# Moving the next tile's layer-norm statistics into the up-projection of a feed-forward layer

### What does this kernel compute?

```python
x = x + attn_a(layernorm(x), ...)      # 16 heads of 64
x = x + ffn(layernorm(x), w1, b1, w2, b2)
x = x + attn_b(layernorm(x), ...)
x = x + ffn(layernorm(x), w1, b1, w2, b2)   # the same weights again

def layernorm(x, eps=1e-5):
    m = mean(x, axis=-1); v = var(x, axis=-1)
    return (x - m) / sqrt(v + eps)
def ffn(x, w1, b1, w2, b2):            # 1024 -> 4096 -> 1024
    return gelu(x @ w1 + b1) @ w2 + b2
```

### What was edited?

The function now returns three parts. `stats` runs ahead of block 16 of the up-projection, `bcast` ahead of block 28, `apply_chunk` as before. The sum over X is made from a bfloat16 copy, which VectorE writes into two alternating buffers, in place of float32 matmuls on X itself.

```diff
-        def emit_ln_ffn(ts, dst, dst_off, xsq_off):
+        def emit_ln_ffn(ts, dst, dst_off, xb_off, xsq_off):
...
+            def stats():
+                p.wait(nc.tensor, "dve")
+                p.wait(nc.scalar, "dve")
+                mmd = {}
+                for c in range(NCH):
...
+                    if c >= 2:
+                        p.wait(nc.vector, "te", mmd[c - 2])
+                        p.wait(nc.scalar, "te", mmd[c - 2])
+                    v = vop("tensor_copy", xb, X[:, tcol(c):tcol(c) + QW])
+                    sq = sop("activation", xsq, X[:, tcol(c):tcol(c) + QW],
+                             AF.Square)
+                    p.wait(nc.tensor, "dve", v)
+                    nc.tensor.matmul(PS_C[0:1, 0:512], ones_b[:, 0:1], xb,
+                                     start=(c == 0), stop=(c == NCH - 1))
-                nc.tensor.matmul(PS_C[0:1, 0:512], ones_f[:, 0:1],
-                                 X[:, tcol(c):tcol(c) + QW],
-                                 start=(c == 0), stop=(c == NCH - 1))
+                    p.wait(nc.tensor, "act", sq)
+                    mmd[c] = p.inc(
+                        nc.tensor.matmul(PS_C[0:1, 512:1024], ones_b[:, 0:1],
+                                         xsq, start=(c == 0),
+                                         stop=(c == NCH - 1)),
+                        "te", 1)
...
+                state["a"] = sop("activation", VARV, VARV, AF.Exp, scale=-0.5)
+
+            def bcast():
+                p.wait(nc.tensor, "act", state["a"])
+                p.wait(nc.tensor, "dve")
+                nc.tensor.matmul(PS_C[:, 0:512], ones_f[0:1, :], MEAN,
+                                 start=True, stop=True)
+                state["t"] = p.inc(
+                    nc.tensor.matmul(PS_C[:, 512:1024], ones_f[0:1, :], VARV,
+                                     start=True, stop=True), "te", 1)
...
+                ln_next = None
+                if ts + 1 < NTS:
+                    hoff_n = (lambda pn: (lambda c: pn * 4096 + c * 512))((ts + 1) % 2)
+                    ln_next = emit_ln_ffn(ts + 1, BIG2, hoff_n, OF_XB, OF_XSQ)
                 for uc in range(NUC):
+                    if ln_next is not None:
+                        if uc == 16:
+                            ln_next[0]()
+                        elif uc == 28:
+                            ln_next[1]()
...
-                    apply_chunk = emit_ln_ffn(ts + 1, BIG2, hoff_n, OF_XSQ)
```

More of the change, by code:

```diff
@@ new lines, in emit_ln_ffn @@
+            state = {}
+            def stats():
[3 more added lines that the diff above has]
+                for c in range(NCH):
+                    xb = POOL[:, xb_off + (c % 2) * 512:
+                              xb_off + (c % 2) * 512 + 512]
+                    xsq = POOL[:, xsq_off + (c % 2) * 512:
+                               xsq_off + (c % 2) * 512 + 512]
+                    if c >= 2:
[13 more added lines that the diff above has]
+                        "te", 1)
+                p.wait(nc.vector, "te", mmd[NCH - 1])
+                vop("tensor_scalar_mul", MEAN, PS_C[0:1, 0:512], 1.0 / D)
+                vop("tensor_mul", VARV, MEAN, MEAN)
+                v = vop("scalar_tensor_tensor", VARV, PS_C[0:1, 512:1024],
+                        1.0 / D, VARV, ALU.mult, ALU.subtract)
+                p.wait(nc.scalar, "dve", v)
+                sop("activation", VARV, VARV, AF.Ln, bias=epsb[0:1, 0:1])
+                state["a"] = sop("activation", VARV, VARV, AF.Exp, scale=-0.5)
@@ L612, in apply_chunk @@
+            def bcast():
[6 more added lines that the diff above has]
+                                     start=True, stop=True), "te", 1)
             def apply_chunk(c):
                 if c == 0:
-                    p.wait(nc.vector, "te", t)
+                    p.wait(nc.vector, "te", state["t"])
@@ L617, in apply_chunk @@
                     TSC, PS_C[:, 512:1024])
-            return apply_chunk
+            return stats, bcast, apply_chunk
         def emit_ffn():
@@ L676, in emit_ffn @@
                                               bias=b_b1(uc))
-                apply_chunk = None
                 if ts + 1 < NTS:
@@ L680, in emit_ffn @@
                     load_w1(ts + 1, 1)
-                    hoff_n = (lambda pn: (lambda c: pn * 4096 + c * 512))((ts + 1) % 2)
-                    apply_chunk = emit_ln_ffn(ts + 1, BIG2, hoff_n, OF_XSQ)
                 obanks = [(PS_A, 512), (PS_B, 512), (PS_D, 0)]
@@ L705, in emit_ffn @@
                     obank_ev[fo % 3] = ev[fo]
-                    if apply_chunk is not None:
-                        apply_chunk(fo)
-                if apply_chunk is not None:
+                    if ln_next is not None:
+                        ln_next[2](fo)
+                if ln_next is not None:
                     ln_dve_next[0] = p.cnt["dve"]
```

### Where does the old version spend its time?

One profiled execution on the slowest core, in us unless ns is written; L12 is line 12 of the kernel. 1 busy time (PEld: TensorE's weight loads), 2 busy tenths in 40 slices (PEclk: granted clock), 3 DMA queues, 4 the chain that ended last, 5 costly groups with the idle time before them and its releaser, 6 DMA issues.

```text
span 3473.4 us, 33643 instructions; the slowest of 8 cores (3448.4 to 3473.4 us)
## 1 busy us (share of the span) xinstructions
PE 2659.6 (77%) x10712; PEld 921.3 (27%) x10712; DVE 1100.7 (32%) x1522; ACT 1605.3 (46%) x1800; POOL 64.3 (2%) x122
## 2 busy tenths in 40 slices
PE   4557878687862898898847778787878756889886
PEld 1111222122220343333313322222222212334333
DVE  3543444344533010120243334453444340201110
ACT  2248988798900312212213259893989302131220
POOL 0000000000000000000000000000000000000000
PEclk9657999799986999999968889998999888999998
DMA  3000000000017514413011110001000047151342
GB/s 110 0 1 7 5 4 4 3 4 4 5 20 116 102 25 73 70 28 73 1 18 24 17 23 4 4 5 26 5 4 5 12 73 131 24 97 29 69 73 97
DMA packets 32805, 120.99 MB, mean 35 GB/s; under 512 B 7552, under 2 KB 11648, under 8 KB 22400
## 3 DMA queue, kind: packets, MB, share of 16 engines
q0 software_dynamic: 20832, 97.53, 16.4%
q1 hardware_dynamic: 11808, 21.32, 2.0%
HBM read 203.50 MB, written 8.39 MB: 61 GB/s over the span
## 4 chain that ended last, share of the span: by engine, by line
PE 51%; ACT 20%; DVE 12%; DMA 8%; issue 5%; another core or an unknown queue 3%; DVEq 0%; SPq 0%; ACTq 0%; POOLq 0%; POOL 0%
ACT POOL L461 17%; DMA POOL<-w_h 6%; PE PS_A L694 5%; PE PS_B L694 5%; PE PS_A L664 5%; PE PS_B L664 4%; PE PS_D L694 3%; PE PS_A L400 3%; PE PS_C L476 3%; DVE SCR L138 3%; DVE sstat L138 2%; PE PS_D L476 2%; DVE PF L138 2%; PE PS_A L867 2%
## 5 line engine op out<-in xcount | busy, mean ns | idle before, releaser
L461 ACT ACTIVATE POOL<-PS_A,ebias 128x1024 bf16<-128x1024 f32 x512 | 571.3, 1116 | 103.5 <-PE PS_C L480 41.0
L461 ACT ACTIVATE POOL<-PS_B,ebias 128x1024 bf16<-128x1024 f32 x512 | 571.3, 1116 | 24.9 <-PE PS_C L480 8.5
L664 PE MATMUL PS_A<-BIG,POOL 128*128 128x512 bf16 x1024 | 254.2, 393 | 174.7 <-DMA POOL<-w_h 154.6
L142 ACT ACT_TABLE_LOAD x16 | 20.5, 1283 | 568.1 <-PE PS_A L664 506.5
L400 PE MATMUL PS_A<-BIG,POOL 64*128 64x512 bf16 x512 | 197.0, 385 | 99.3 <-ACT POOL L461 97.0
L664 PE MATMUL PS_B<-BIG,POOL 128*128 128x512 bf16 x1024 | 248.1, 386 | 0.0
L400 PE MATMUL PS_B<-BIG,POOL 64*128 64x512 bf16 x512 | 196.9, 385 | 60.8 <-ACT POOL L461 59.2
L476 PE MATMUL PS_C<-POOL 128*65 128x512 bf16 x512 | 213.3, 417 | 30.0 <-DVE SCR L138 30.0
L138 DVE RECIPROCAL PF<-SCR 33x512 f32<-33x512 f32 x64 | 214.1, 3345 | 68.8 <-DMA SCR<-PF 68.8
L476 PE MATMUL PS_D<-POOL 128*65 128x512 bf16 x512 | 208.3, 407 | 6.3 <-ACT POOL L461 6.3
L405 PE MATMUL PS_B<-BIG,POOL 64*128 64x512 bf16 x512 | 202.1, 395 | 0.0
(11 more groups left out here) (154 smaller groups left out, 3160.8 us busy)
## 6 DMA issues: line engine op xcount, KB each, us to landing
POOL<-w_h POOLq DMA_DIRECT2D x64, 1024.0 KB, 8.6
POOL<-w_h POOLq DMA_DIRECT2D x2, 8192.0 KB, 58.3
X<-xT SPq DMA_DIRECT2D x8, 1024.0 KB, 22.7
yT<-X SPq DMA_DIRECT2D x8, 1024.0 KB, 12.2
BIG<-POOL SPq DMA_DIRECT2D x64, 64.0 KB, 1.9
POOL<-wqkv_kv POOLq DMA_DIRECT2D x16, 256.0 KB, 4.4
POOL<-wqkv_q POOLq DMA_DIRECT2D x16, 256.0 KB, 3.7
POOL<-fco_h POOLq DMA_DIRECT2D x8, 256.0 KB, 3.6
```

Of the source, the lines that this page charges most:

```text
L142: return p.inc(getattr(nc.scalar, name)(*a, **k), "act", 1)
L461: nc.scalar.activation(psb, PSx[:, :], AF.Exp, bias=ebias[:, c:c + 1], scale=0.125),
L664: tt = nc.tensor.matmul(PSx[:, ucoff:ucoff + 512], wg[:, dc * 512 + j * 128: dc * 512 + j * 128 + 128], BIG2[:, hoff(dc):hoff(dc) + 512], ...
```

### What were the times without the change?

| what | value |
|---|---|
| measured time, median of 2 runs | 3495.93 us (3472.45 to 3519.42) |
| profiled execution, its own time | 3474.42 us |
| its span, slowest core | 3473.4 us (cores 3448.4 to 3473.4) |
| TensorE busy | 2659.6 us, 77% of the span |
| ScalarE busy | 1605.3 us, 46% |
| VectorE busy | 1100.7 us, 32% |
| DMA | 120.99 MB, mean 35 GB/s |

### What did the forecast say?

TensorE was taken to set the pace in the FFN. Per boundary 17.7 + 1.5 - 6.2 = 13 us, six times 78 us, took 3474 us to about 3396 us, 2.2% less; range 3365 to 3438 us.

### Did it help?

The edit saved 2.6% of the run time.

The changed kernel takes 0.9741 of the time before, 95% interval [0.9711, 0.9771]: 2.6% faster. Its profiled execution took 3393.88 us with a span of 3392.8 us, where before had 3474.42 us and 3473.4 us; these two alone give 0.9768. The forecast was 3396 us, 2.2% less; the runs took 3390.82 to 3398.69 us. (In part of the executions of either kernel the cores of a die run at a lowered clock; the ratio and all times here leave those out.)

A forecast was written before the change was run, and what follows sets the result against it.

The forecast's parts named there:

- the boundary loses 17.7 us: Between up- and down-projection: 18.79 us shrink to the last tile's 1.08 us, so 17.7 us leave, six times.
- 1.5 us of the slow first down-projection matmuls: First 32 down-projection matmuls: 9.72 us behind the norm, 7.07 us without it; 1.5 us counted as gained.
- The statistics' stall: Inside the up-projection: eight squares at 0.7 us follow the 16th Gelu, about 1.7 us of lead; TensorE stalls 7.3 us.
- the broadcast at 2 us: Inside the up-projection: the broadcast costs about 2 us where TensorE is warm, from 1.09 us for half of it.
- the wait for the Gelu behind the table loads: Up-projection: table loads of 1.28 us come between Gelus; four PSUM banks, 6.9 us of matmuls, leave 0.5 us.
- three weight waits of 1.7 us: Up-projection: two weight waits behind the statistics and one behind the broadcast vanish, 1.7 us on average, 5.1 us.
- the 1.5 us added for a clock that falls in the stall: Up-projection: 1.5 us added to the net 4.7 us coming back, for a clock falling in the stall.
- the net return of 6.2 us per tile: Time coming back inside the up-projection: net 4.7 us plus 1.5 us for the clock.
- the sum of 13 us per tile: Gain per boundary: 17.7 + 1.5 - 6.2 = 13 us, six times 78 us.
- The other side that was named: Chunk exchange 1.2 us, weight waits shifted, cold broadcast 3.7 us: some 4 us per boundary, 3450 us; within 2% had 0.40.

### Why was the prediction right, and where two of its terms were off?

Main cause, shown: the norm's serial part (statistics on TensorE and ScalarE, three row operations on VectorE, a table load, Ln, Exp, then the broadcast on TensorE) no longer stands still in front of TensorE. It took 18.8 us between up- and down-projection and now leaves 1.1 us there, six times; 6.6 us per tile come back in the up-projection. What makes it pay is the distance between statistics and broadcast. With both moved ahead of block 16, side by side, the kernel took 0.9959 of the time before, where the changed kernel would be at about 0.979 of those same runs (an estimate from 3393.88 us against their mean of 3468.4), because TensorE again waited 5.55 us for Exp and ran its broadcast and the matmuls behind it at a lowered clock.

- That the boundary loses 17.7 us was right: 17.7 measured. It could be read from the last tile, which had no norm at that place.
- That 1.5 us of the slow first down-projection matmuls are gained was close: 1.8 us (8.9 to 7.1). The forecast had read 2.65 us from its rows and gave no reason for counting less.
- The statistics' stall was put at 7.3 us and is 7.06; the broadcast at 2 us and is 1.91; the wait for the Gelu behind the table loads at 0.5 us and is 0.49. The squares' pace on ScalarE, a lead of one Gelu and one square, and the four PSUM banks gave these.
- Mis-sized: that three weight waits of 1.7 us, 5.1 us per tile, vanish. The three do vanish, but they are not equal. On the slowest core the wait at block 16 was 2.37 us in the mean of the six tiles, those at blocks 20 and 28, which came only in part of the tiles, 0.36 and 0.62 us: 3.35 us in all, of which 0.15 us is left. All weight waits of the six tiles, without the layers' first loads, fell from 50.1 us (28 waits) to 28.8 us (14), 3.55 us per tile, and by 3.0 us in the mean of the eight cores. With half of the weight loads left out of both kernels, which all but ends the waits, the change was worth 55.5 us in the layers instead of 76.4, and the up-projection grew by 10.3 us per tile instead of 6.4 (means of the eight cores).
- Also mis-sized: the 1.5 us added for a clock that falls in the stall. The granted clock is 1.00 in the stall and behind it. TensorE keeps working in it, 5.32 us of 7.00.
- These two errors have opposite signs, so the net return of 6.2 us per tile came close to the measured 6.6, and the sum of 13 us per tile to 12.9. That closeness is luck. With the measured terms, 7.06 + 1.91 + 0.49 - 3.55, 5.9 us come back; what the other 0.7 us are is open.
- The other side that was named (an exchange of 1.2 us a chunk, weight waits only shifted, a slow broadcast of 3.7 us: 3450 us) did not come about: a chunk takes 0.72 us, the broadcast 1.91 us, and of the 18 us of waits that went in six tiles the two last tiles gave back 2.4 us (means of the eight cores).

The cheaper sum, which the forecast didn't price by itself, is the small part. Put in alone at the old place it moved the kernel by nothing that can be measured (0.9999, interval [0.9960, 1.0037]); the new place with the float32 sum gave 0.9814, where both together would be at about 0.979. In the new place it saves about 11 us in the layers, because there the stall runs at ScalarE's 0.72 us a chunk instead of TensorE's 1.07.

### What carries over to other kernels?

A serial chain of work through several engines is best split where it changes engines, and its halves put so far apart in the in-order stream of the busy engine that the other engines' part is over before the second half comes up; moving it as a whole gained about a sixth of it here (11.6 of 76.4 us in the layers, mean of the eight cores). Only distances of none and of 12 blocks were tried; from the end of the statistics to the end of Exp 5.4 us passed (1166.11 to 1171.48), some three blocks of 1.73 us. A passage without the work, such as the last tile here, prices the boundary before anything is built. Waits for weights fill part of the moved work, but count the waits that are there, at the places that the work will cover, rather than take a mean.

### What did the runs show of the hardware?

- TensorE's granted clock was 1.00 through the statistics and fell in the idle stretch behind them. With statistics and broadcast together ahead of block 16, in order: the statistics (matmuls in 5.40 us of 7.10), the idle stretch (0.70 in the mean), the broadcast (0.50) and the next eight matmuls (0.52); then two of the weight loads among those eight:

```profile
1160.10:1167.20 7.10, 5.40 (x16) 1.19 (x15) 2.56 (x6) 5.72 (x9) 0.53 (x1) 1.00 0.72 128
1167.20:1172.70 5.50, 0.00 (x0) 0.00 (x0) 2.04 (x3) 2.63 (x3) 0.00 (x0) 0.70 0.22 46
1172.70:1176.40 3.70, 3.67 (x4) 1.16 (x4) 0.00 (x0) 0.00 (x0) 0.00 (x0) 0.50 0.02 4
1176.40:1179.80 3.40, 3.40 (x10) 1.25 (x10) 0.00 (x0) 0.00 (x0) 0.00 (x0) 0.52 0.00 0
...
1177.24 0.15 PEld L685 LDWEIGHTS PS_A<-BIG,POOL 128*128 128x128 bf16 x1 [0.28 <-issue]
1177.67 0.15 PEld L685 LDWEIGHTS PS_A<-BIG,POOL 128*128 128x128 bf16 x1 [0.28 <-issue]
```

  In that slow part the weight loads stand 0.43 us apart, the 1.2 GHz level, and at full clock 6.91 / 32 = 0.216 us, the 2.4 GHz level. By the Trainium skill, TensorE: Matmul & The Clock Gate, section "Wait — 56ns, not 53.3ns?", matmuls of 512 columns start 426.7 ns apart cold and 215.7 ns warm; the trace agrees.
- The same broadcast of four one-row float32 passes took 1.91 us at full clock, between matmuls, and 3.75 us behind that idle stretch of 5.5 us.
- A table switch between Exp and Gelu cost 1.37 us in the changed kernel: Exp ends at 1170.85 + 0.63 = 1171.48 us and the Gelu starts at 1172.85, the load itself taking 1.28 us. The Trainium skill, ScalarE: Activation LUTs, section "What ACT_TABLE_LOAD costs", gives 1.28 us and a drain of 1.38 us on top, 2.66 us for every switch; no such drain shows on ScalarE here, and the measurement decides.
